# Flamingo cross-attention block with an int-coded feed-forward: operand loads, store waits, second weights and second bias moved around the stage boundaries

### Which function is being tuned?

```python
# x (4, 1024, 512), ctx_768 (4, 2048, 384), 16 heads of 32, all float32
q = (layernorm(x) @ Wq + bq); k = (ctx_768 @ Wk + bk); v = (ctx_768 @ Wv + bv)      # split into heads
attn = softmax(clip(einsum('bhqd,bhkd->bhqk', q, k) * scale, -1e4, 1e4))
a = einsum('bhqk,bkhd->bqhd', attn, v).reshape(B, Nq, Cq) @ Wo + bo
x = x + tanh(g_xattn[0]) * a
h = layernorm(x)
y = layernorm(h) * ln_gamma + ln_beta
w1 = (fc1_q - 128) * fc1_scales        # (512, 2048) integer codes, a scale for each 128 rows and column
w2 = (fc2_q - 128) * fc2_scales        # (2048, 512)
z = silu(y @ w1 + fc1_bias) @ w2 + fc2_bias
return x + tanh(g_ffn[0]) * (h + 0.5 * z)
```

### Which lines change?

The second chunk's operands (attention output and inverses) are now fetched into the spare space and the third chunk's into the buffers that the second had; the second chunk's are fetched as soon as the first chunk's are divided, the third chunk's when the last unit but one has been folded, and VectorE waits for that fold before it writes the second chunk's split parts. The inverses for the first chunk are issued ahead of the last row maxima. The attention no longer ends with a wait for its last stores; the projection waits for them before it reads the last sums, which it now does after its other first loads. The output weights are fetched at the attention's start once the first scores are there, behind the bias. Two of the four groups of the second weights are fetched within the projection, the scales and then the codes. The feed-forward restores one tile of the second weights ahead of its first step instead of three, the first chunk's residual products (`keep`) move from ahead of the steps into the first four steps, and GpSimd adds the second bias to each tile of 128 rows instead of the chunk of 512.

```diff
@@ -19,6 +19,8 @@
...
 ZERO_POINT = 128.0
+GROUP = 4
+W2_EARLY = 2
@@ -569,15 +571,14 @@
...
         x_rows = x.rearrange("b (t p) c -> (b t) p c", p=P)
-        out_in = [(H["k_stack"][1], H["k_stack"][2]), (T["oT_in1"], T["inverse1"])]
...
             if half == 0:
-                return out_in[0][which][:, :].bitcast(F32).rearrange("p (k n) -> p k n", n=BANK)
-            return out_in[1][which][:, :, :]
+                return H["k_stack"][1 + which][:, :].bitcast(F32).rearrange("p (k n) -> p k n", n=BANK)
+            return T[("oT_in0", "inverse0")[which]]
...
@@ -606,13 +607,13 @@
             pool.memset(ones[:, :], 1.0).then_inc(const, 1)
-            pool.wait_ge(wo_split, 1)
-            pool.tensor_tensor(T["w_lo"][:, :, :], T["wo_raw"][:, :, :], T["w_hi"][:, :, :].bitcast(F32),
-                               ALU.subtract).then_inc(wo_split, 1)
             pool.wait_ge(bias_done, 3)
...
             pool.tensor_tensor(bias, bias.bitcast(F32), bias_lo, ALU.add).then_inc(bias_done, 1)
+            pool.wait_ge(wo_split, 1)
+            pool.tensor_tensor(T["w_lo"][:, :, :], T["wo_raw"][:, :, :], T["w_hi"][:, :, :].bitcast(F32),
+                               ALU.subtract).then_inc(wo_split, 1)
             run_steps(pool, step, UNITS, BODY, first=1)
...
@@ -647,26 +648,28 @@
                 if (n := at(base, slot, 2, BUFS, N_HEADS)) is not None:
-                    lay_out_maxima(n, (slot - 2) % BUFS, 1)
                     if isinstance(n, int) and n == N_HEADS - 1:
...
                         load_inverse(0)
+                    lay_out_maxima(n, (slot - 2) % BUFS, 1)
...
                     for half in range(HALVES):
-                        if last and half == 1:
...
-                            sp.wait_ge(fold_done, UNITS - 1)
+                        if last and half == 0:
...
+                            sp.wait_ge(out_divided, QT)
                             load_outputs(1)
...
+                            sp.wait_ge(fold_done, UNITS - 1)
+                            load_third()
+                        if last and half == 1:
...
                                     .then_inc(T["x_loaded"][c], 16)
-                            sp.wait_ge(out_lo, QT)
-                            load_third()
                         sp.wait_ge(gather_done, HALVES * n + half + 1)
...
@@ -698,11 +701,11 @@
...
-                sp.dma_start(T["oT_in0"][:, :, :], oT_d[HEADS * D:2 * HEADS * D, 0:BANK].rearrange("(k p) n -> p k n", p=P)) \
+                sp.dma_start(T["oT_in1"][:, :, :], oT_d[HEADS * D:2 * HEADS * D, 0:BANK].rearrange("(k p) n -> p k n", p=P)) \
                     .then_inc(T["o_loaded"], 16)
...
                 for g in range(P // D):
-                    sp.dma_start(T["inverse0"][D * g:D * (g + 1), :, :], heads[g].partition_broadcast(D)) \
+                    sp.dma_start(T["inverse1"][D * g:D * (g + 1), :, :], heads[g].partition_broadcast(D)) \
                         .then_inc(T["o_loaded"], 16)
...
@@ -712,8 +715,10 @@
...
+            sp.wait_ge(score_done, 1)
+            sp.dma_start(bias_lo, bo.partition_broadcast(2)).then_inc(bias_in, 16)
             sp.dma_start(T["wo_raw"][:, :, :], wo.rearrange("(k p) n -> p k n", p=P)).then_inc(wo_loaded, 16)
-            sp.dma_start(bias_lo, bo.partition_broadcast(2)).then_inc(bias_in, 16)
             for i, g in enumerate((g_attn, g_ffn)):
...
@@ -722,7 +727,6 @@
...
                 sp.wait_ge(row_loaded[half], 64 * N_HEADS)
-                sp.wait_ge(stored[half], 64 * N_HEADS)
...
@@ -923,8 +927,6 @@
...
         def _(act):
-            act.wait_ge(wo_loaded, 16)
-            act.activation(T["w_hi"][:, :, :], T["wo_raw"][:, :, :], ACT.Identity).then_inc(wo_split, 1)
...
@@ -932,6 +934,8 @@
...
             act.activation(bias_lo, bias_lo, ACT.Identity, scale=A["ident"][0:2, 1:2]).then_inc(bias_done, 1)
+            act.wait_ge(wo_loaded, 16)
+            act.activation(T["w_hi"][:, :, :], T["wo_raw"][:, :, :], ACT.Identity).then_inc(wo_split, 1)
             by_path(act, act_steps)
...
@@ -1041,6 +1045,9 @@
...
                 dve.wait_ge(out_loaded[half], 80)
+                if half:
...
+                    dve.wait_ge(fold_done, UNITS - 1)
                 for kt in range(QT):
...
@@ -1084,7 +1091,18 @@
-def project_out(k, A, T, x, oT_d, sum_d, inv_d, x1_d, x_keep, w1_codes, w1, w1_loaded, ff_in, fc1_scales):
+def load_w2(sp, w2_raw, fc2_q, fc2_scales, w2_loaded, i, which=(1, 0)):
...
+    q = slice(GROUP * i, GROUP * (i + 1))
+    for part in which:
+        if part:
+            sp.dma_start(w2_raw[1][:, q, :], fc2_q.rearrange("(k p) n -> p k n", p=P)[:, q, :]).then_inc(w2_loaded[i], 16)
+        else:
+            sp.dma_start(w2_raw[0][:, BANK * q.start:BANK * q.stop], fc2_scales[q, :]
+                         .rearrange("k n -> (k n)").partition_broadcast(P)).then_inc(w2_loaded[i], 16)
...
+def project_out(k, A, T, x, oT_d, sum_d, inv_d, x1_d, x_keep, w1_codes, w1, w1_loaded, ff_in, fc1_scales, w2_in):
@@ -1151,7 +1169,7 @@
...
             def load_outputs(s):
-                batch, half, par = s // PER, s % PER, s % 2
+                batch, half, par = s // PER, s % PER, (s + 1) % 2
                 cols = slice(BANK * half, BANK * (half + 1))
...
@@ -1178,8 +1196,6 @@
...
-            for i in range(3):
-                sp.dma_start(sums[:, i, :], by_partition(sum_d[i])).then_inc(sums_in, 16)
             load_outputs(3)
...
@@ -1188,6 +1204,11 @@
...
+            for stored in T["stored"]:
+                sp.wait_ge(stored, 64 * B * HEADS)
+            for i in range(3):
+                sp.dma_start(sums[:, i, :], by_partition(sum_d[i])).then_inc(sums_in, 16)
             for s in range(1, CH):
...
@@ -1197,6 +1218,13 @@
...
+            sp.wait_ge(olo_done, KT * (CH - 1 - AHEAD))
+            for i in range(W2_EARLY):
+                load_w2(sp, *w2_in, T["w2_loaded"], i, (0,))
+            sp.wait_ge(out_done, TT * (CH - 2))
+            for i in range(W2_EARLY):
+                load_w2(sp, *w2_in, T["w2_loaded"], i, (1,))
             for i in range(3):
...
@@ -1310,8 +1338,7 @@
...
     LAG = 2
-    GROUP = 4
-    W2_AHEAD = 3
+    W2_AHEAD = 1
     out_rows = out.rearrange("b (t p) c -> (b t) p c", p=P)
...
@@ -1387,12 +1413,9 @@
...
-            for i in range(FT // GROUP):
-                q = slice(GROUP * i, GROUP * (i + 1))
-                sp.dma_start(w2_raw[1][:, q, :], fc2_q.rearrange("(k p) n -> p k n", p=P)[:, q, :]) \
-                    .then_inc(w2_loaded[i], 16)
-                sp.dma_start(w2_raw[0][:, BANK * q.start:BANK * q.stop], fc2_scales[q, :]
-                             .rearrange("k n -> (k n)").partition_broadcast(P)).then_inc(w2_loaded[i], 16)
...
+            for i in range(W2_EARLY, FT // GROUP):
+                load_w2(sp, w2_raw, fc2_q, fc2_scales, w2_loaded, i)
             run_steps(sp, step, CH, 2, first=1, last=1)
...
@@ -1493,9 +1516,10 @@
...
                 c = 2 * base + slot
-                pool.wait_ge(kept_done, TT * c + TT)
-                pool.tensor_tensor(x_in[slot][:, :, :], x_in[slot][:, :, :],
-                                   b2_half[:, :].unsqueeze(1).to_broadcast([P, TT, C]), ALU.add).then_inc(base_done, 1)
+                for t in range(TT):
+                    pool.wait_ge(kept_done, TT * c + t + 1)
+                    pool.tensor_tensor(x_in[slot][:, t, :], x_in[slot][:, t, :], b2_half[:, :], ALU.add) \
+                        .then_inc(base_done, 1)
...
@@ -1569,6 +1593,8 @@
...
                         split_weight(piece)
+                    if isinstance(s, int) and s < TT:
+                        keep(0, 0, s)
                     if isinstance(s, int) and s == SECOND:
...
@@ -1585,7 +1611,7 @@
...
                     dve.wait_ge(second_done, FT * chunk + FT)
-                    dve.wait_ge(base_done, chunk + 1)
+                    dve.wait_ge(base_done, TT * chunk + TT)
                     for t in range(TT):
...
@@ -1595,20 +1621,10 @@
...
                 split_h(0, 0, kt)
-            for t in range(TT):
-                keep(0, 0, t)
             for piece in pieces_at(-1):
...
-def weight_space(k, ctx, name, tiles, cols):
...
-    with ExitStack() as first:
-        raw = [k.sb(first, f"{name}_scales", [P, tiles * cols]), k.sb(first, f"{name}_codes", [P, tiles, cols], I32)]
-    return raw, [k.sb(ctx, f"{name}_{part}", [P, tiles, cols], F32R) for part in ("hi", "lo")]
```

More of the change, by code:

```diff
@@ L552, in attend @@
         gather_done = sem("gather_done")
-        stored = [sem(f"stored{i}") for i in range(2)]
+        stored = T["stored"]
         sums_in = sem("sums_in")
@@ L1120, in project_out @@
         inv_stored = sem("inv_stored")
-        o_loaded = [T["o_loaded"], sem("o_loaded1")]
+        o_loaded = [sem("o_loaded0"), T["o_loaded"]]
         x_loaded = T["x_loaded"] + [sem("x_loaded2")]
@@ L1144, in _ @@
             for s in range(AHEAD, CH):
-                par = s % 2
+                par = (s + 1) % 2
```

(19 more changed lines are left out.)

### What does the profiler show before the change?

One profiled execution on the slowest core, in us unless ns is written; L12 is line 12 of the kernel. 1 busy time (PEld: TensorE's weight loads), 2 busy tenths in 40 slices (PEclk: granted clock), 3 DMA queues, 4 the chain that ended last, 5 costly groups with the idle time before them and its releaser, 6 DMA issues. The chain is left out here.

```text
span 3065.2 us, 50985 instructions
## 1 busy us (share of the span) xinstructions
PE 2958.2 (97%) x14950; PEld 1792.3 (58%) x14950; DVE 2152.3 (70%) x3162; ACT 1632.5 (53%) x2967; POOL 1834.8 (60%) x882
## 2 busy tenths in 40 slices
PE   8999979999999999999999999999979799999999
PEld 6888754444444444444444444444437577777777
DVE  5555557777777777777777777777748787777775
ACT  3222226666666666666666666666631444444443
POOL 4655638888888888888888888888853000000000
PEclk9999979999999999999999999999989799999999
DMA  5666762222122222212222221222158200000000
GB/s 201 226 233 220 234 205 47 59 62 58 46 62 62 49 55 62 61 44 62 62 51 53 62 61 43 62 62 53 43 142 281 110 28 28 28 28 25 17 14 28
DMA packets 142418, 255.27 MB, mean 83 GB/s; under 512 B 18971, under 2 KB 61043, under 8 KB 135157
## 3 DMA queue, kind: packets, MB, share of 16 engines
q1 hardware_dynamic: 142324, 254.13, 29.3%
HBM read 162.32 MB, written 91.23 MB: 83 GB/s over the span
## 5 line engine op out<-in xcount | busy, mean ns | idle before, releaser
L947 DVE TENSOR_REDUCE at_half_max<-ps 128x1 f32<-128x1024 f32 x1024 | 1216.4, 1219 | 462.4 <-PE ps L740 456.7
L740 PE MATMUL ps<-k_stack,q_stack 96*128 96x512 f32 x2048 | 706.2, 427 | 16.9 <-issue 13.0
L759 PE MATMUL ps<-q_stack,k_stack 98*128 98x512 f32 x2048 | 657.0, 402 | 1.3 <-ACT probT L885 1.0
L885 ACT ACTIVATE probT<-ps 128x512 f32<-128x512 f32 x1024 | 536.2, 603 | 229.1 <-PE ps L759 229.0
L885 ACT ACTIVATE at_probT<-ps 128x512 f32<-128x512 f32 x1024 | 536.5, 603 | 220.2 <-PE ps L759 220.2
L740 PEld LDWEIGHTS ps<-k_stack,q_stack 96*128 96x128 f32 x2048 | 349.5, 191 | 494.9 <-issue 327.6
L605 POOL TENSOR_TENSOR at_gp_sum<-at_gp_sum,probT 128x1024 f32<-128x1024 f32 x256 | 610.2, 2384 | 21.4 <-ACT probT L885 0.4
L605 POOL TENSOR_TENSOR at_gp_sum<-at_gp_sum,at_probT 128x1024 f32<-128x1024 f32 x256 | 609.6, 2381 | 21.2
L759 PEld LDWEIGHTS ps<-q_stack,k_stack 98*128 98x128 f32 x2048 | 385.1, 188 | 173.7 <-ACT probT L885 53.0
L1497 POOL TENSOR_TENSOR x_keep<-x_keep,b_half 128x2048 f32<-128x2048 f32 x8 | 37.5, 4684 | 545.0 <-DVE x_keep L1520 545.0
L1550 DVE SCALAR_TENSOR_TENSOR ff_acc<-ps,s_t,ff_acc 128x512 f32<-128x512 f32 x384 | 288.0, 750 | 20.3 <-DVE ff_acc L1550 0.5
(11 more groups left out here) (199 smaller groups left out, 3877.4 us busy)
## 6 DMA issues: line engine op xcount, KB each, us to landing
k_stack<-kT_hi SPq DMA_DIRECT2D x128, 256.0 KB, 4.9
kT_hi<-pi_out_hi SPq DMA_DIRECT2D x16, 1024.0 KB, 4.4
kT_lo<-pi_out_lo SPq DMA_DIRECT2D x16, 1024.0 KB, 6.7
v_heads<-pi_v_out SPq DMA_DIRECT2D x16, 1024.0 KB, 10.5
q_stack<-qT_hi SPq DMA_DIRECT2D x128, 128.0 KB, 3.4
k_stack<-kT_lo SPq DMA_DIRECT2D x64, 256.0 KB, 4.3
v_head<-v_heads SPq DMA_DIRECT2D x64, 256.0 KB, 5.1
pi_c_in<-in_ctx_dram SPq DMA_DIRECT2D x16, 768.0 KB, 9.9
```

The source lines that it names most:

```text
L740: mm = pe.matmul(ps[:, n, :], q_stack[buf][0:PARTS, rows], k_stack[buf][0:PARTS, BANK * n:BANK * (n + 1)], start=True, stop=True)
L759: pe.matmul(ps[:, key_bank(lane, kv), :], k_stack[buf][0:rows, P * kv:P * (kv + 1)], q_stack[buf][0:rows, q:q + BANK], start=True, stop=Tr ...
L885: act.activation(probT[lane % 2][:, kv, :], src, ACT.Exp).then_inc(exp_done, 1)
L947: dve.tensor_reduce(dst, src, AX_X, ALU.max).then_inc(max_done, 1)
```

### How long did it take before?

| what | value |
| --- | --- |
| median of three executions | 3061.96 us (3056.42 to 3062.79) |
| the profiled execution: time, span | 3066.97 us, 3065.2 us |
| TensorE matmuls busy | 2958.2 us, 97% of the span |
| VectorE busy | 2152.3 us, 70% |
| ScalarE busy | 1632.5 us, 53% |
| GpSimd busy | 1834.8 us, 60% |
| attention stage | to 2288.8 us |
| output projection stage | 2288.8 to 2382.5 us |
| feed-forward stage | 2382.5 us to the end |

### Faster or slower?

Change in run time: -0.74%.

The changed kernel takes 3038.10 us (median; 3036.82 to 3039.83) against 3062.35 us before on the same chip: ratio 0.9926, 95% interval 0.9913 to 0.9940, 24.3 us faster. In a second comparison, on another occasion, it took 3037.36 us against 3063.39 us, ratio 0.9913 (0.9899 to 0.9927). The forecast was 3046 us, with a range of 3037 to 3056 us.

A forecast was written before the change was run, and what follows sets the result against it. TensorE is busy for 97% of the span, so its idle time around the three changed places counts. Terms: 10.9 + 2.5 - 2 + 3.5 + 1 = 16 us, giving 3046 us, range 3037 to 3056.

The forecast's parts named there:

- The end of the attention: Attention's hand-over to the projection: the stage ends when its last stores are issued, about 2277.9 us, not landed: minus 10.9 us.
- The operands of the first chunk: Before the projection: inverses go out about 3 us sooner, so TensorE's 4.82 us wait shortens by about 2.5 us.
- The projection: Projection: DMA engines 97% busy are the near-limit, so an earlier start gives back some 2 us.
- The feed-forward's start: Before the feed-forward's second step: of TensorE's 9.02 us wait only 3.5 us is won, since VectorE paces the steps.
- The second bias by row tile: Later feed-forward chunks: one 5.10 us VectorE hold becomes four of about 1.1 us, same sum, worth 1 us in all.
- The forecast's way to a time that is not faster: Four 1.1 us holds cost TensorE fully in seven chunks, projection transfer-bound: 8 and 9 us back, about 3063 us; slower 0.03.

### Why was the prediction right in direction and too small in size?

The forecast was 16 us, to 3046 us, and 24.3 us came, to 3038.10 us, near the lower edge of its range. The main cause of the 24.3 us is the hand-over from the attention to the projection. TensorE stood 13.69 us there before and 2.49 us after, and from the start of the last fold to the projection's first matmul it went from 15.61 us to 4.41 us: 11.2 us. Next come the first chunk of the feed-forward with 6.3 us, the shorter wait for the first chunk's operands with 2.6 us, and the second bias by row tile with 3.3 us in the trace of the changed kernel with that addition by chunk again (1.0 us of them in the feed-forward's first chunk). By the two kernels' traces the terms add up to 27.1 us, some 3 us more than the medians. Against the forecast they lie 0.3 us higher at the stage's end, 0.1 us at the first operands, 3.2 us in the projection, 2.8 us at the feed-forward's start and 4.8 us in the later chunks.

**The end of the attention, forecast 10.9 us: right.** The forecast took the stage's end to be the landing of the last stores behind the operand loads, and the new end their issue at 2277.9 us. Both were so: with the wait gone from the kernel before the stage ended sooner, and in the changed kernel the projection starts 0.6 us behind the last store's issue. Two limits stood close together, and it took both parts of the change to get past them:

| from last fold to projection | loads as before | loads moved |
| --- | --- | --- |
| stores waited for | 15.61 us | 9.71 and 6.18 us |
| stores not waited for | 9.04 us | 4.41 us |

With the wait moved alone in the kernel before, the stage ended with VectorE's last split, 0.3 us behind it, since the second chunk's operands came late: 6.6 us gained in the gap and 4.5 us in the whole time. With the loads moved and the wait put back, the time was 3039.34 us against 3037.36 us without it on the same chip, in ranges that overlap. So each part alone gives 6 to 9 us in the gap, and once the loads have moved the wait is worth only about 2 us of the whole time: with the earlier loads VectorE's splits end at 2270.3 us, before the last stores are issued (until 2273.8 us), and fewer transfers stand ahead of the stores. In the second run with the loads moved and the wait kept, the DMA engines ran dry at about 2271.3 us and the stage ended near 2273.4 us. The Trainium skill, in "DMA: Bandwidth & Descriptors", section "Anatomy of one DMA — SWDGE (gpsimd) path", gives a transfer about 2 us of fixed time, mostly the receipt that its last byte has landed. Our transfers are issued by SyncE, not by GpSimd, and the two traces show 2.1 and 2.7 us between idle DMA engines and the stage's end.

**The operands of the first chunk, forecast 2.5 us: right.** Issued ahead of the last maxima, the inverses went out at 2228.32 us instead of 2233.05 us, and TensorE's wait fell from 4.82 us to 2.18 us, in every profile with this order (2.18 to 2.19 us). It did not fall by the full 4.7 us. Of VectorE's three operations ahead of TensorE's first product, a multiplication, a rounding and a subtraction, the last two ran beside GpSimd's additions and were held in both kernels (2.46 and 2.71 us before, 2.48 and 2.72 us after). Starting sooner, the multiplication was held too: 2.67 us instead of 0.69 us, which gives back 2.0 us.

**The projection, forecast 2 us lost: missed.** The step was that a stage whose DMA engines are 97% busy gives back part of an earlier start. In the changed kernel it took 94.85 and 95.07 us, against 96.09 us before: a gain of 1.2 us, with TensorE idle for 8.8 us instead of 10.3 us. The loads moved with the start: the second chunk's 2 MB were issued 19.9 us ahead of the last fold instead of 9.4 us (2250.05 us instead of 2263.85 us), the third chunk's 11.3 us instead of 3.4 us. With only the store wait moved, the start came 6.6 us sooner behind the fold and the operand loads did not, and the stage took 98.78 us. But TensorE was idle for 10.3 us there too, as before; the 2.7 us are the same products at a granted clock of 0.93 instead of 0.96. So these profiles do not show the forecast's mechanism, TensorE waiting longer on transfers because it started sooner. With only the feed-forward's front as before, which leaves the projection alone, the stage took 97.55 us, with TensorE idle for 9.9 us: a term of 1 or 2 us in it lies within its drift.

**The feed-forward's start, forecast 3.5 us: mis-sized, about 6 us.** With the three weight pieces and the residual products ahead of the first step again, the first chunk took 5.9 us longer and the whole kernel 3043.45 us. The forecast reckoned that most of the 9.02 us wait comes back in steps that VectorE paces, and left the clock out. The first half came true: over the chunk TensorE's idle time fell from 21.3 to 17.7 us, by 3.5 us, as shorter waits appeared in the steps. The other 2.7 us are TensorE's busy time for the same products, 97.6 us instead of 100.2 us. Busy time by stretch over the chunk, the kernel before first, the changed kernel second (columns: TensorE, its weight loads, VectorE, ScalarE, GpSimd, granted clock, DMA share, GB/s):

```profile
2382.60:2504.10 121.50, 100.22 (x381) 75.01 (x382) 100.01 (x154) 55.86 (x84) 9.82 (x2) 0.85 0.18 70
```

```profile
2366.90:2482.20 115.30, 97.56 (x381) 70.89 (x382) 99.96 (x154) 55.87 (x84) 11.82 (x8) 0.93 0.10 37
```

TensorE no longer stood for 9.02 us and was granted 0.93 of its full 2.4 GHz over the chunk instead of 0.85, less of it at the half level of 1.2 GHz. With the old front put back the chunk was 5.8 to 5.9 us longer than in the two profiles of the changed kernel, 4.1 and 5.0 us of it idle time and 1.8 and 0.8 us busy time. The split varies more than the sum, so that the idle time met the forecast's 3.5 us so closely is in part luck.

VectorE's busy time over the chunk is the same in both kernels, 100.01 and 99.96 us. What went away is its idle time: 0.78 us in each of three pieces in a row while ScalarE rounds, now in one piece, and its waits for ScalarE's rounded activations at the start of a step, 11.1 us in ten waits before and 7.0 us in six after. Part of the 9.02 us was also a hold by GpSimd, which the forecast did not see. Timeline of the kernel before, the addition of the second bias and the first piece's subtraction, which takes 0.69 us in the other two pieces:

```profile
2393.94 4.88 POOL L1497 TENSOR_TENSOR x_keep<-x_keep,b_half 128x2048 f32<-128x2048 f32 x1 [29.42 <-DVE x_keep L1520]
```

```profile
2395.24 4.13 DVE L1531 TENSOR_TENSOR w_lo<-ff_temp,w_hi 128x512 fp32r<-128x512 f32 x1 [0.78 <-ACT w_hi L1461]
```

In the changed kernel the holds are shorter and lie in the first steps: in three of the first four a subtraction takes 1.8 us.

**The second bias by row tile, forecast 1 us over the later chunks: mis-sized.** GpSimd's addition and VectorE's subtraction of the same moment do not run together: the subtraction of 0.69 us took 5.10 us beside the whole-chunk addition (4.59 us) and 1.79 us beside each quarter (1.29 us). The sum of the holds is the same, 4.4 us, as forecast. What differs is how much of it reaches TensorE. In undisturbed chunks inside the loop the time from output to output is 79.52 us before and 79.05 us after, 0.5 us each, and with the addition by chunk put back it is 79.49 us again; in the third chunk TensorE's idle time is 1.5 us instead of 2.1 us. That TensorE covers part of each short hold with matmuls in hand is how I read it; no run shows that by itself.

With the addition by chunk put back, the six later chunks took 2.3 us and the first 1.0 us more, and the kernel 3042.57 us. The 5.8 us between the traces of the two kernels hold more than that: in the kernel before three of these chunks had a stretch at the half clock behind TensorE's gap, in the changed kernel two, with the addition by chunk put back one; such a chunk takes about 1.5 us more (81.08 us instead of 79.52 us). How often that happens differs from one profile to the next of the same code (482.98 and 485.45 us over the six chunks), so it is drift more than an effect that was shown.

The Trainium skill, in "SBUF — State Buffer", section "Who interferes with whom", says that a VectorE instruction with two SBUF inputs contends with a GpSimd instruction that reads SBUF. The trace agrees: the subtraction reads two SBUF tiles and is held. Four residual additions at the projection's start, each with one input from PSUM and one SBUF tile, ran beside GpSimd's multiplications in 2.71 us, no longer than the four at the end of the first chunk of the feed-forward with GpSimd idle (2.73 us):

```profile
2288.79 5.46 POOL L1148 TENSOR_TENSOR spare<-spare 128x512 f32<-128x512 f32 x4 [22.32 <-POOLq L511]
```

```profile
2289.10 2.71 DVE L1269 SCALAR_TENSOR_TENSOR x_keep<-ps,tanhs,x_keep 128x512 f32<-128x512 f32 x4
```

The forecast's way to a time that is not faster took four holds of 1.1 us in each of seven chunks for 8 us; at their full length they would be 31 us. Nothing of it came: the chunks got shorter.

**What the forecast did not tell apart.** The early fetch of the second weights brings nothing that five executions can show: with all of them fetched at the feed-forward's start the kernel took 3037.65 us against 3037.36 us. The later fetch of the output weights and the new order on ScalarE and GpSimd at the attention's start were not tried alone.

### What carries over to other kernels?

Where a stage waits for its last stores, see what stands ahead of them in the queue and which engine ends next: dropping the wait alone gave 6.6 us of the 11.2 us that it gave together with earlier loads, as the operands that another engine still had to split were late too. Before taking work for "moved, not removed" because its engine paces the stage, compare that engine's busy time with the stage's length; the idle time in its round trips is what can be won. And split a gain or a loss into TensorE's idle time and its busy time for the same products: here 2.7 us twice were the granted clock and no wait. And do not fetch earlier than the first use asks for: a median time to landing over queued transfers says little about the first of them.

### What did the runs show of the hardware?

In the changed kernel with the wait for the stores put back, it took 9.71 us from the last fold to the projection's first matmul on one occasion and 6.18 us on another, with the same code. In the first, the attention's last units had run 1.6 us faster (24.54 us instead of 26.10 us from the first chunk's projection to the last fold, without a stretch at the half clock), and the transfers had not. The DMA engines ran dry at about 2271.3 us in both, 7.0 and 4.0 us behind the last fold's start: a faster engine met the transfers earlier and waited longer. Over the whole time the two executions, 3036.6 us and 3037.5 us in span, hardly differ.
